# First feed-forward layer of a transformer block by seven quarter products, its results kept in DRAM

## What was changed

Block 0 keeps the old first layer, with its tiles in another order. The other 15 blocks run it in 8 rounds each. A round makes 4 feature tiles from quarters of W1 and of the block: 56 matmuls of 256 columns. ScalarE copies one part of the products out of PSUM, VectorE combines all in four additions of 128x1024, and ScalarE applies Gelu. The results of 15 blocks go to DRAM (`hs`, four transfers of 1 MB for each block) and are read again in a last stage of all blocks, with V and the second layer. Sums of W1's quarters are formed by VectorE during block 0, sums of the block's quarters by GpSimd (those of block 1 by VectorE). W2 goes to DRAM in the first stage and comes back as quarters, whose sums GpSimd forms now. The second layer has six banks in place of four, and V uses banks 4 and 5.

```diff
+    hs_h = nc.dram_tensor("hs", [(NG - 1) * 512, 4096], F16, kind="Internal")
+    w2d_h = nc.dram_tensor("w2d", [FF, D], FP8, kind="Internal")
...
# TensorE
-            for f in range(NFT):
-                ...
-                for j in range(NJ):
-                    k = t.matmul(bank(4 + f % 2), w1s[:, j * FF + f * 128:j * FF + (f + 1) * 128],
-                                 xnt[:, slot + j * 512:slot + (j + 1) * 512], start=j == 0, stop=j == NJ - 1)
+        def half(b, h, w, f, x):
+            for j in range(4):
+                k = t.matmul(bank(b)[:, h * 256:(h + 1) * 256], w[:, j, f * 128:(f + 1) * 128], x[:, j, :],
+                             start=j == 0, stop=j == 3)
+            return k
+        for R in range(NR):
+            i, u = R // 8 + 1, R % 8
+            b11, b22 = bq(i, 0, 0, xnt), bq(i, 1, 1, xnt)
+            if R == 0:
+                t.wait_ge(v_w1, 24)
+                t.wait_ge(v_xs, 5)
+            elif u == 0:
+                t.wait_ge(p_xs, 5 * (i - 1))
+            if R >= 1:
+                t.wait_ge(a_s, 2 * R)
+            for q in range(2):
+                half(q, 0, w1sum(2), 2 * u + q, b22)
+                k = half(q, 1, w1sum(1), 2 * u + q, b11)
+            k.then_inc(pe_w, 1)
+            if R >= 1:
+                t.wait_ge(v_c, 4 * (R - 1) + 2)
+            for q in range(2):
+                half(2 + q, 0, w1q(1, 1), 2 * u + q, bq(i, 1, 0, xnt16))
+                k = half(2 + q, 1, w1q(0, 0), 2 * u + q, bq(i, 0, 1, xnt16))
+            k.then_inc(pe_x, 1)
+            if R >= 2:
+                t.wait_ge(v_c, 4 * (R - 2) + 3)
+            for q in range(2):
+                k = half(6 + R % 2, q, w1sum(0), 2 * u + q, bsum(i, 0))
+            k.then_inc(pe_m, 1)
+            ...
+            for q in range(2):
+                half(4 + q, 0, w1q(0, 1), 2 * u + q, bsum(i, 2))
+                k = half(4 + q, 1, w1q(1, 0), 2 * u + q, bsum(i, 1))
+            k.then_inc(pe_y, 1)
...
# VectorE, each round
+            v.wait_ge(pe_x, R + 1)
+            v.wait_ge(a_s, 2 * R + 1)
+            v.tensor_tensor(c[:, :, 0:4:3, :], x, s[:, :, 0:2, :], ALU.subtract).then_inc(v_c, 1)
+            v.wait_ge(a_s, 2 * R + 2)
+            v.tensor_tensor(c[:, :, 1:3, :], x, s[:, :, 1:3, :], ALU.add).then_inc(v_c, 1)
+            v.wait_ge(pe_m, R + 1)
+            v.wait_ge(v_c, 4 * R + 1)
+            v.tensor_tensor(c[:, :, 0:4:3, :], c[:, :, 0:4:3, :], m1, ALU.add).then_inc(v_c, 1)
+            v.wait_ge(pe_y, R + 1)
+            v.wait_ge(v_c, 4 * R + 3)
+            v.tensor_tensor(c[:, :, 0:4:3, :], c[:, :, 0:4:3, :], y, ALU.add).then_inc(v_c, 1)
...
# ScalarE, each round: copies of this round, then the four Gelus of the round before
+            a.activation(sc[:, :, 0:512], w, AF.Copy).then_inc(a_s, 1)
+            a.activation(sc[:, :, 512:768], w[:, :, 0:256], AF.Copy).then_inc(a_s, 1)
+            if R >= 1:
+                gelus(R - 1)
...
# GpSimd
+        for i in range(2, NG):
+            gp.wait_ge(d_xr[i % 2], 16 * (i // 2))
+            for out, a, b, op in xn_sums(i):
+                gp.tensor_tensor(out, a, b, op).then_inc(p_xs, 1)
+            if i - 2 < 5:
+                gp.wait_ge(d_w2q, 16 * 4)
+                out, a, b, op = w2_sums[i - 2]
+                for f in range(0, 16, 2):
+                    fs = slice(f, f + 2)
+                    gp.tensor_tensor(out[:, fs, :], a[:, fs, :], b[:, fs, :], op, saturate=False).then_inc(p_w2, 1)
...
# start of the last stage, TensorE
+        t.wait_ge(p_w2, 40)
+        t.wait_ge(a_g, 4 * (NR - 1))
```

More of the change, by code:

```diff
@@ L116, in build_program @@
     qt = r1[:, 8192:16384]
-    ht = r1[:].bitcast(F16)
-    w2x = xnt[:, 8192:20480].bitcast(FP8)
-    hx = xnt[:, 20480:32768].bitcast(F16)
+    w1x = w2s[:, 0:24576]
+    xnt16 = xnt[:].bitcast(F16)
+    scp = xnt[:, 26624:32768].bitcast(F32)
+    ctm = r2[:, 0:4096]
+    r1h = r1[:].bitcast(F16)
+    w2qs = {(0, 0): w2s[:, 24576:32768], (0, 1): r1[:, 12288:16384].bitcast(FP8),
+            (1, 0): r2[:, 4096:6144].bitcast(FP8), (1, 1): r2[:, 6144:8192].bitcast(FP8)}
+    w2x = xnt[:, 14336:26624].bitcast(FP8)
+    hxs = [[xnt16[:, 26624 + s * 2048:26624 + (s + 1) * 2048] for s in range(3)],
+           [w2s[:, 16384:20480].bitcast(F16), w2s[:, 20480:24576].bitcast(F16), xnt16[:, 12288:14336]]]
     xld = r2[:, 0:4096]
@@ L126, in build_program @@
     stg = r2[:, 6144:9216]
-    xo = r2[:, 0:5120]
-    wv = r2[:, 5120:9216].bitcast(BF16)
+    xo = [w2s[:, 8192:12288].bitcast(F32), w2s[:, 12288:16384].bitcast(F32), xnt[:, 10240:12288].bitcast(F32),
+          r2[:, 2048:3072], r2[:, 3072:4096]]
+    wv = ([r3[:, j * 512:(j + 1) * 512].bitcast(BF16) for j in range(4)] +
+          [r2[:, 8192 + j * 512:8192 + (j + 1) * 512].bitcast(BF16) for j in range(2)] +
+          [xnt[:, 8192 + j * 1024:8192 + (j + 1) * 1024] for j in range(2)])
     wbk = r3[:, 0:1024]
@@ L135, in build_program @@
     maskneg = r3[:, 2176:2240].bitcast(BF16)
[L137 to L138 removed]
+    bvb = r2[:, 0:1024]
+    b2b = r2[:, 1024:2048]
     ps = ctx.enter_context(nc.psum_tensor("ps", [128, 8 * 512], F32))
@@ L162, in build_program @@
     d_out = [sem(f"d_out{i}") for i in range(5)]
+    d_w2d = sem("d_w2d")
+    d_w2q = sem("d_w2q")
+    d_hs = [sem(f"d_hs{i}") for i in range(3)]
+    d_hl = [sem(f"d_hl{i}") for i in range(2)]
+    d_xv = [sem(f"d_xv{i}") for i in range(2)]
     pe_t = sem("pe_t")
@@ L173, in build_program @@
     pe_o = sem("pe_o")
+    pe_w = sem("pe_w")
+    pe_x = sem("pe_x")
+    pe_m = sem("pe_m")
+    pe_y = sem("pe_y")
     a_own = sem("a_own")
@@ L185, in build_program @@
     a_h = sem("a_h")
+    a_s = sem("a_s")
+    a_g = sem("a_g")
     v_own = sem("v_own")
@@ L205, in build_program @@
     v_hx = sem("v_hx")
-    v_w2 = sem("v_w2")
+    v_w1 = sem("v_w1")
+    v_xs = sem("v_xs")
+    v_df = sem("v_df")
+    v_c = sem("v_c")
     p_add = sem("p_add")
+    p_xs = sem("p_xs")
+    p_w2 = sem("p_w2")
     def tb(n):
@@ L308, in build_program, with hc, bsum, bq @@
     order = list(range(G, NG)) + list(range(G))
+    NR = 8 * (NG - 1)
+    def hc(i, v):
+        c = 4 * i + v
+        return xnt16[:, 0:4096] if c == 4 * NG - 1 else r1h[:, c % 3 * 4096:(c % 3 + 1) * 4096]
+    def bsum(i, s):
+        o = 8192 + i % 2 * 3072 + s * 1024
+        return xnt16[:, o:o + 1024].rearrange("p (j c) -> p j c", j=4)
+    def bq(i, k, h, t):
+        return t[:, i % 2 * 4096:(i % 2 + 1) * 4096].rearrange("p (j c) -> p j c", j=NJ)[:, 4 * k:4 * k + 4, h * 256:(h + 1) * 256]
@@ new lines, in xn_sums, with w1q, w1sum @@
+    def xn_sums(i):
+        b11, b12, b21, b22 = (bq(i, k, h, xnt) for k in range(2) for h in range(2))
+        return ((bsum(i, 0), b11, b22, ALU.add), (bsum(i, 1), b11, b12, ALU.add), (bsum(i, 2), b21, b22, ALU.add),
+                (bq(i, 0, 1, xnt16), b12, b22, ALU.subtract), (bq(i, 1, 0, xnt16), b21, b11, ALU.subtract))
+    def w1q(i, k):
+        return w1s[:].rearrange("p (j f) -> p j f", j=NJ)[:, 4 * k:4 * k + 4, i * 2048:(i + 1) * 2048]
+    def w1sum(s):
+        return w1x[:, s * 8192:(s + 1) * 8192].rearrange("p (j f) -> p j f", j=4)
@@ L368, in sync_prog @@
                 load_x(n + 4)
-        sp.wait_ge(v_xn, NT)
+        sp.wait_ge(d_w2d, 16 * NFT)
+        sp.wait_ge(pe_t, NT)
         sp.wait_ge(v_dot, NT)
-        sp.wait_ge(pe_t, NT)
-        def load_xo(k):
[L375 to L379, removed]
+        sp.wait_ge(v_w, 64)
+        sp.wait_ge(pe_s, tb(NG))
+        for k in range(2):
+            for j in range(2):
+                sp.dma_start(w2q(k, j), w2d_h.ap()[k * 2048:(k + 1) * 2048, j * 512:(j + 1) * 512
+                                                   ].rearrange("(f p) c -> p f c", p=128)).then_inc(d_w2q, 16)
@@ new lines, in sync_prog @@
+        for i in range(NG):
+            for v in range(4):
+                if v == 3 and 2 <= i + 2 < NG:
+                    if i == 0:
+                        sp.wait_ge(pe_h, NFT)
+                    else:
+                        sp.wait_ge(pe_y, 8 * i)
+                    sp.dma_start(xnt[:, i % 2 * 4096:(i % 2 + 1) * 4096],
+                                 xs_h.ap()[order[i + 2] * 128:(order[i + 2] + 1) * 128, :]).then_inc(d_xr[i % 2], 16)
+                if i < NG - 1:
+                    if i == 0:
+                        sp.wait_ge(a_h, 8 * (v + 1))
+                    else:
+                        sp.wait_ge(a_g, 32 * (i - 1) + 8 * (v + 1))
+                    c = 4 * i + v
+                    sp.dma_start(hs_h.ap()[c * 128:(c + 1) * 128, :], hc(i, v)).then_inc(d_hs[c % 3], 16)
@@ new lines, in load_xo, with load_xv @@
+        def load_xo(k):
+            sp.dma_start(xo[k % 5], x_rows(row_tile(k))).then_inc(d_xo[k % 5], 16)
+        def load_xv(i):
+            s = (i + 1) % 2
+            sp.dma_start(xnt[:, s * 4096:(s + 1) * 4096], xs_h.ap()[order2[i] * 128:(order2[i] + 1) * 128, :]
+                         ).then_inc(d_xv[s], 16)
+        sp.wait_ge(d_xs, 16 * NG)
```

(200 more changed lines are left out.)

140 lines of the change are left out of this document (66 added, 74 removed).

## The computation

```python
x  = L0_attn_X                                   # (16, 4096, 1024) float32
xn = layernorm(x)
Q = xn @ Wq + bq;  K = xn @ Wk + bk;  V = xn @ Wv + bv
A = softmax(tril(Q @ K.T) / sqrt(1024), axis=2)
attn = einsum('bqk,bql->bql', A, V)              # A summed over k, times V
h = gelu(xn @ ternary(W1).T + b1)                # W1 (4096, 1024), entries -1, 0, 1
ffn = h @ ternary(W2).T + b2                     # W2 (1024, 4096)
out = x + attn + ffn
```

## Baseline

| | |
|---|---|
| three timed runs, us | 2666.37, 2924.32, 3018.11 |
| the profiled execution's own time, us | 2664.97 |
| its span, slowest core, us | 2663.2 |
| spans of the eight cores, us | 2657.2 to 2663.2 |
| mean granted TensorE clock of the cores | 0.998 to 0.999 |
| busy: TensorE (PE) | 2629.6 us, 99% |
| busy: VectorE (DVE) | 1220.3 us, 46% |
| busy: ScalarE (ACT) | 798.0 us, 30% |
| busy: GpSimd (POOL) | 219.2 us, 8% |
| chain of work that ended last | PE 98%, DMA 1% |
| DRAM traffic of the core | 163.27 MB read, 48.23 MB written |

### Profiler output for the unedited kernel

The page is one execution under the profiler, slowest core; times in us unless marked ns, Lnnn a source line. Parts: engine busy times, 40 slices in busy tenths (PEclk is TensorE's granted clock), DMA queues, the critical chain, the costliest instruction groups (busy, mean ns, idle before and its releaser), DMA issues.

```text
span 2663.2 us, 35266 instructions; the slowest of 8 cores (2657.2 to 2663.2 us)
## 1 busy us (share of the span) xinstructions
PE 2629.6 (99%) x12828; PEld 1221.1 (46%) x12828; DVE 1220.3 (46%) x2055; ACT 798.0 (30%) x1468; POOL 219.2 (8%) x200
## 2 busy tenths in 40 slices
PE   7999999999999999999999999999999999999999
PEld 3454444544444444444444444444444444444444
DVE  5555876688687342433324243332424333242423
ACT  3676675555442213030211203021120302112030
POOL 0011110000001100001010100101010000101000
PEclk9999999999999999999999999999999999999999
DMA  8456663344240211112021101202011110202000
GB/s 290 152 198 211 215 209 106 111 149 144 88 95 1 79 32 48 32 48 79 1 79 32 48 32 48 79 2 79 24 56 32 48 62 18 79 11 69 32 24 32
DMA packets 55800, 211.69 MB, mean 79 GB/s; under 512 B 6176, under 2 KB 6704, under 8 KB 52048
## 3 DMA queue, kind: packets, MB, share of 16 engines
q1 hardware_dynamic: 34848, 138.03, 15.1%
q0 software_dynamic: 19632, 69.30, 8.5%
q10 hardware_dynamic: 1152, 2.10, 0.3%
HBM read 163.27 MB, written 48.23 MB: 79 GB/s over the span
## 4 chain that ended last, share of the span: by engine, by line
PE 98%; DMA 1%; ACT 0%; DVE 0%; issue 0%; SPq 0%; DVEq 0%; ACTq 0%
PE ps L940 33%; PE ps L923 29%; PE ps L828 17%; PE ps L815 8%; PE ps L911 8%; PE ps L795 1%; DMA xnt<-wqt 1%; PE ps L863 1%; SPq L348 0%; ACT xnt L732 0%; PE ps L832 0%; DVE r L491 0%; PE ps L875 0%; DVE r L654 0%; ACT ps L709 0%
## 5 line engine op out<-in xcount | busy, mean ns | idle before, releaser
L940 PE MATMUL ps<-xnt,w1s 128*128 128x512 bf16 x4096 | 886.8, 379 | 2.7 <-ACT ps L709 1.8
L786 ACT ACTIVATE r<-ps,b1l 128x512 f16<-128x512 f32 x512 | 352.6, 689 | 1462.4 <-PE ps L940 1462.4
L940 PEld LDWEIGHTS ps<-xnt,w1s 128*128 128x128 fp8e4 x4096 | 400.6, 98 | 486.4 <-issue 3.6
L654 DVE TENSOR_TENSOR r<-r,ps 128x512 f32<-128x512 f32 x384 | 264.1, 688 | 500.5 <-PE ps L923 482.8
L828 PE MATMUL ps<-xnt,r 128*128 128x512 bf16 (+3 forms) x2304 | 471.0, 361 | 0.0
L661 DVE TENSOR_TENSOR xnt<-r 128x512 f16<-128x512 f16 x128 | 54.6, 426 | 595.7 <-ACT r L786 595.7
L828 PEld LDWEIGHTS ps<-xnt,r 128*128 128x128 bf16 x2304 | 216.8, 98 | 222.0
L449 POOL TENSOR_TENSOR r<-r 128x1024 f32<-128x1024 f32 x62 | 145.4, 2346 | 1633.4 <-DMA r<-x 1564.5
L491 DVE TENSOR_REDUCE r<-ps 128x1 f32<-128x512 f32 (+3 forms) x288 | 183.8, 644 | 167.7 <-PE ps L828 163.4
L709 ACT ACTIVATE ps<-ps,r 128x512 f32<-128x512 f32 (+3 forms) x288 | 180.6, 627 | 182.9 <-DVE r L491 181.3
L815 PE MATMUL ps<-xnt,r 128*128 128x512 bf16 x1024 | 227.6, 383 | 6.3 <-ACT xnt L732 6.3
(11 more groups left out here) (86 smaller groups left out, 1325.5 us busy)
## 6 DMA issues: line engine op xcount, KB each, us to landing
r<-x SPq DMA_DIRECT2D x125, 512.0 KB, 4.6
out<-r SPq DMA_DIRECT2D x64, 512.0 KB, 3.9
w2s<-w1t POOLq DMA_DIRECT2D x32, 512.0 KB, 6.1
w2s<-w2t POOLq DMA_DIRECT2D x32, 512.0 KB, 4.9
r<-w1t POOLq DMA_DIRECT2D x32, 512.0 KB, 5.1
r<-w2t POOLq DMA_DIRECT2D x32, 512.0 KB, 4.2
xs<-xnt SPq DMA_DIRECT2D x14, 1024.0 KB, 4.4
xnt<-xs SPq DMA_DIRECT2D x14, 1024.0 KB, 7.4
```

What stands on the lines that cost most here:

```text
L654: v.tensor_tensor(xh, xh, bank(m % 4), ALU.subtract if minus else ALU.add).then_inc(v_o, 1)
L786: a.activation(ht[:, f * 512:(f + 1) * 512], bank(4 + f % 2), AF.Gelu, bias=b1l[:, f:f + 1]).then_inc(a_h, 1)
L940: k = t.matmul(bank(4 + f % 2), w1s[:, j * FF + f * 128:j * FF + (f + 1) * 128], xnt[:, slot + j * 512:slot + (j + 1) * 512], start=j == 0 ...
```

## A guess before measuring

The prediction took TensorE, busy 99% of the span, to bound the kernel. From 2665 us it subtracted 101 for fifteen shorter first layers and added 4 for two changes of stage: 2567 us, between 2555 and 2620.

## Timing with the edit

The kernel now needs 3.4% less time.

| | before | after |
|---|---|---|
| median of four timed runs, us | 2795.35 | 2575.34 |
| runs that are compared, us | 2664.03, 2666.37 | 2573.52, 2574.93, 2575.74 |
| ratio of these, 95% interval | 1 | 0.9661 (0.9633 to 0.9689) |
| the profiled execution's own time, us | 2664.97 | 2574.93 |
| its span, slowest core, us | 2663.2 | 2573.4 |

The kernel became faster by 3.4%, about 90 us. The medians before (2795.35, and 2924.32 of the first three) hold runs in which one die was granted a lower clock; every comparison here is between runs without that, from 2665 us before.

What follows compares the result with a forecast made beforehand.

Steps and rivals of the forecast that it cites:

- The direction and the mechanism: Whole kernel: TensorE bounds it, seven eighths of the columns remain in 15 blocks, other engines fit; faster by over 2%, chance 0.82.
- the saving of the rounds: First layer of fifteen blocks: a block takes 48.6 to 48.9 us in place of 55.4, saving 98 to 104 us.
- the upper bound of 104 us: First layer of fifteen blocks: the most that the narrower matmuls were forecast to save, 104 us.
- The changes of stage: TensorE's waits: about 1 us before the first round, about 3 us before the last stage, 4 us in the sum.
- The base: Whole kernel: the time before the change from which the sum starts, 2665 us.
- The rival: Rounds: VectorE and waits between engines set a 7.1 us pace, 120 us more, about 2690 us; no chance of its own.
- The prediction's estimate of VectorE's work: One round: four additions of 128x1024 at about 1.28 us, 5.2 us, with small waits 5.5, within 6.1 us.
- a cost of up to 50 us: GpSimd's sums beside the rounds: fp8 sums at twice the time would cost up to 50 us; no chance of its own.

## Review

### Why the prediction was right in its mechanism and wrong in a term of its sum

**The direction and the mechanism were right.** The prediction said that TensorE bounds the kernel, that a first layer of one eighth fewer columns shortens fifteen blocks, and that the other engines fit beside it. The main cause of the measured outcome, 90 us or 3.4% less, is just that: TensorE runs 56 matmuls of 256 columns for every 32 of 512 before, and fifteen first layers take 733.7 us in place of 828.8. With one of the seven products of each round computed twice, so that there are eight again, and all the rest of the change kept, the kernel took 2675.9 us against 2574.9, slightly more than the 2665 of the kernel before; the kernel before with the matmuls of its first layer cut to 256 columns took 2676.1. So the order of stages, the results through DRAM and the sums on other engines bring nothing of their own, and cost next to nothing.

**The step that failed is the saving of the rounds: "98 to 104 us", 101 in the sum, measured 95.0.** The prediction took 55.42 us for a block's first layer before and about 48.7 after. The 55.42 us hold the way of the last matmul through the array: from start to start it is 55.25, 2.5 us less in fifteen blocks. And a block of rounds took 48.92, which is 3.5 us more in fifteen. The second part has a cause that the upper bound of 104 us, seven eighths of 55.42 and no more, had left out: from start to start a matmul of 512 columns takes 0.2158 us and one of 256 columns 0.1092. The difference of 256 columns is 0.1067 us, 2.4 GHz, and what is left over is 2.5 ns for each matmul whatever its width. Halving the width doubles the number, so a block pays this amount 448 times, where seven eighths of the wide ones would have paid it 224 times. The kernel before with its first layer in halves showed it alone: 55.89 us a block in place of 55.25. Seven eighths of 55.25 would be 48.3 us; with 224 matmuls more at 2.5 ns it is 48.9, and 48.9 was measured. The Trainium skill, "TensorE: Matmul & The Clock Gate", "Wait — 56ns, not 53.3ns?", states a fixed cost of about 2.5 ns for each matmul at the full clock; by that rule the traces here agree.

**The changes of stage came out right in sum, and by luck: 4 us forecast, 4.2 measured.** Forecast were a wait of 1 us before the first round and one of 3 us before the last stage. Before the first round TensorE did not wait at all. At the entry of the last stage it waited 2.0 us for the last Gelus, as foreseen, but two things followed that had not been: the clock fell to its 1.2 GHz level for the next matmuls (1.7 us on six of eight cores), and VectorE's first sums were held up by GpSimd, which reached TensorE as a wait of 2.1 us on the slowest core. The end of the program, which no term had, gave 1.7 us back. Without GpSimd's bias additions the kernel took 2572.8 us, against 2574.9.

**The base.** The sum "2665 - 101 + 4, near 2567" starts from the profiled execution, and the two runs that are compared took 2664.03 and 2666.37 us. With 95.0 for the saving, 4.2 for the stages and the 1.0 us by which the first stage was longer, the sum gives 2575, which was measured; 6 of the 8 us between this and 2567 are those of the saving. The prediction does not say why its base is not the median of the timed runs, 2924.32 us: whoever sets 2567 against that median, or against the later 2795.35, reads a gain of 357 or 228 us, where the runs that can be compared show 90.

**The rival was real, but one addition away.** The prediction's way to a slower kernel was a round paced by VectorE, 7.1 us long, and 2690 us. VectorE's four additions take 4.9 us in a round of 6.11. With two of them nearly left out, 2.1 us less work, the round stayed the same; with a fifth addition of 1.22 us it stayed the same, and VectorE hardly ever waited for TensorE; with a sixth the round became 7.37 us and the kernel took 2729 us, 2.5% more than the kernel before. The prediction's estimate of VectorE's work, 5.2 to 5.5 us with waits, was a little high, since these additions take 1.22 and not 1.28 us. GpSimd, feared as a cost of up to 50 us, took about 2.1 us for a sum and was done in 26 us of each 49 where it had the sums of the block and those of W2.

### What to carry to other kernels

When the engine that bounds a kernel runs without a gap, fewer columns of matmul are worth their full time, as long as each other engine's work in one turn of the loop, added up from measured lengths, stays below the bounding engine's; here 4.9 of 6.11 us, and the limit was sharp: a fifth addition cost the rounds nothing and a sixth cost the kernel 154 us. Price narrower matmuls from start to start in a long run, not from the length of one or of a group, and add the fixed cost for each matmul that splitting creates. A new stage boundary costs its wait and what comes behind it, here 2.0 us and, on six cores of eight, 1.7 us of lower clock. Where work of the next stage is ready, it can be put into such a wait; no run here tried more of it than the kernel has. Where VectorE's work is near the path, keep GpSimd's additions out of the stretch in which VectorE reads both its inputs from on-chip memory: that was worth about 2 us in the two runs here.

### What the runs showed of the hardware that was not expected

- A matmul costs 2.5 ns beside its columns: 0.1092 us for 256 columns and 0.2158 for 512, with bf16 and f16 operands against fp8 weights alike. A weight load of 98 ns for each 256 columns fits beside them (nine tenths of the time busy); no run here has matmuls without one.
- A wait of 2.0 us on TensorE was followed by a fall of the granted clock to the 1.2 GHz level on six cores of eight, after more than 700 us of unbroken work; it cost 1.7 us there, nearly as much as the wait. Cores 0 and 4 had the same wait and kept the clock. The other runs go the same way: the clock fell at this place on no core where the wait was 1.3 us (an eighth product) or was not there (two additions nearly left out), on seven where it was 2.0 (no bias additions on GpSimd), on three where it was 3.3 in two pieces (five additions), and on all eight where it was 4.1 or more (six additions). So the fall came only behind a wait, and the length of the wait alone does not decide it.
- VectorE's additions of f16 from on-chip memory took up to 2.6 us in place of 0.42 while GpSimd added f32 of 1024 columns (2.34 us); with GpSimd's work taken away none exceeded 0.46 us. Only operations with both their large inputs there were seen to suffer; those with one input in PSUM kept their 1.22 us in the rounds and their 0.69 us in the last stage.
